# A state-space layer and a quantized FFN on eight cores: scan arithmetic moved from GpSimd to VectorE, and one ScalarE step moved within its slot

**Profiler page.** How to read it: one execution, slowest core, us unless ns; L and a number is a source line. 1 busy time by engine, 2 the same in 40 slices (tenths; PEclk the granted TensorE clock), 3 DMA queues, 4 the chain that set the end, 5 groups by cost and what they waited for, 6 DMA issues and landing times.

```text
span 2508.7 us, 26353 instructions; the slowest of 8 cores (2500.3 to 2508.7 us)
## 1 busy us (share of the span) xinstructions
PE 2124.4 (85%) x10668; PEld 1037.6 (41%) x10668; DVE 694.3 (28%) x1327; ACT 538.6 (21%) x608; POOL 161.1 (6%) x253
## 2 busy tenths in 40 slices
PE   0566536659999999999797799999999999988993
PEld 0465513324444444444343344444444444433431
DVE  5547768731111111110101103121212122011015
ACT  2565514551010101014212201101010101322111
POOL 0200130010000000000000000000000000000000
PEclk9877755579999999999898899999999999999997
DMA  2343216652222121215213302333323334122127
GB/s 68 118 152 135 85 57 212 218 150 86 78 74 84 67 84 67 84 68 199 103 47 103 136 1 104 132 128 124 131 96 110 118 134 159 47 78 78 47 98 250
DMA packets 51580, 270.21 MB, mean 108 GB/s; under 512 B 6146, under 2 KB 6146, under 8 KB 34818
## 3 DMA queue, kind: packets, MB, share of 16 engines
q0 software_dynamic: 30528, 146.81, 16.4%
q1 hardware_dynamic: 20356, 117.51, 13.7%
q10 hardware_dynamic: 576, 4.19, 0.4%
HBM read 151.58 MB, written 47.71 MB: 79 GB/s over the span
## 4 chain that ended last, share of the span: by engine, by line
PE 79%; DVE 7%; ACT 5%; DMA 4%; issue 3%; POOL 1%; DVEq 0%; SPq 0%; ACTq 0%; POOLq 0%
PE pB L829 12%; PE pA L829 12%; PE pA L839 12%; PE pA L903 11%; PE pD L839 6%; PE pC L839 6%; PE pB L903 5%; PE pD L903 3%; PE pC L903 3%; ACT arena L581 2%; DMA ysp<-arena 1%; DMA xntsp<-arena 1%; DVE arena L1242 1%; PE pB L715 1%; PE pC L724 1%
## 5 line engine op out<-in xcount | busy, mean ns | idle before, releaser
L903 PE MATMUL pA<-arena 128*128 128x512 bf16 x1232 | 325.6, 385 | 19.9 <-DVE arena L1246 16.4
L829 PE MATMUL pB<-arena 128*128 128x512 bf16 x1408 | 312.9, 381 | 5.5 <-ACT arena L624 5.5
L829 PE MATMUL pA<-arena 128*128 128x512 bf16 x1376 | 306.3, 381 | 4.5 <-DVE arena L1246 4.5
L839 PE MATMUL pA<-arena 128*128 128x512 bf16 x1376 | 304.0, 379 | 0.0
L903 PE MATMUL pB<-arena 128*128 128x512 bf16 x616 | 188.5, 386 | 30.4 <-DVE arena L1246 30.4
L829 PEld LDWEIGHTS pB<-arena 128*128 128x128 bf16 x1408 | 138.2, 98 | 173.0 <-issue 8.3
L829 PEld LDWEIGHTS pA<-arena 128*128 128x128 bf16 x1376 | 135.3, 98 | 168.7 <-issue 8.0
L1210 DVE TENSOR_SCALAR arena<-pA,arena 128x512 bf16<-128x512 f32 x88 | 62.0, 746 | 504.3 <-PE pA L839 472.3
L839 PEld LDWEIGHTS pA<-arena 128*128 128x128 bf16 x1376 | 134.1, 97 | 162.8
L903 PEld LDWEIGHTS pA<-arena 128*128 128x128 bf16 x1232 | 121.8, 99 | 173.7 <-issue 34.9
L1242 DVE TENSOR_TENSOR arena<-pA,arena 128x512 f32<-128x512 f32 x32 | 21.7, 680 | 576.9 <-PE pA L903 525.6
(11 more groups left out here) (221 smaller groups left out, 1907.2 us busy)
## 6 DMA issues: line engine op xcount, KB each, us to landing
arena<-wg POOLq DMA_DIRECT2D x88, 512.0 KB, 3.5
arena<-wu POOLq DMA_DIRECT2D x88, 512.0 KB, 4.3
arena<-u SPq DMA_DIRECT2D x32, 1024.0 KB, 6.7
arena<-wd POOLq DMA_DIRECT2D x16, 1408.0 KB, 5.9
arena<-wd POOLq DMA_DIRECT2D x8, 2816.0 KB, 11.3
arena<-uprev SPq DMA_DIRECT2D x16, 1024.0 KB, 5.7
x1sp<-arena SPq DMA_DIRECT2D x16, 1024.0 KB, 4.6
arena<-x1sp SPq DMA_DIRECT2D x16, 1024.0 KB, 10.2
```

The source lines that it names most:

```text
L829: C.inc(t.matmul(gps[tg], wgbuf[par][:, kt * 128:(kt + 1) * 128], xnt[:, kt * TH + tg * 512: kt * TH + (tg + 1) * 512], start=(kt == 0), s ...
L839: C.inc(t.matmul(ups[tg], wubuf[par][:, kt * 128:(kt + 1) * 128], xnt[:, kt * TH + tg * 512: kt * TH + (tg + 1) * 512], start=(kt == 0), s ...
L903: C.inc(t.matmul(PS2[ti], Hbuf[:, hb * TH + ti * 128: hb * TH + (ti + 1) * 128], wsrc[:, wof * 512:(wof + 1) * 512], start=(hb == 0), stop ...
```

**Starting point.**

| | before |
|---|---|
| median of 3 runs | 2582.45 us (2511.28 to 2727.51) |
| the profiled execution | 2510.24 us |
| its span (slowest core; the eight: 2500.3 to 2508.7) | 2508.7 us |
| PE busy | 2124.4 us (85%) |
| DVE busy | 694.3 us (28%) |
| ACT busy | 538.6 us (21%) |
| POOL busy | 161.1 us (6%) |
| first pass over 32 tiles, about 75 to 320 us, granted clock | 0.72 to 0.79 |
| scans and rotation back, 320 to 350 us | PE busy 0.48 us of 30 |
| output stage, about 350 to 560 us, granted clock | 0.55 to 0.76 |
| first half's gate and up products, 560 to 1160 us | PE busy 598.27 us of 600, clock 1.00 |

**Reference program.**

```python
# layer norm, then the state-space part, for each of 32 complex channels
lam_re = -(softplus(Lambda_unconstrained_re) + EPS + NEG_BIAS)
Lam_bar = exp((lam_re + 1j * Lambda_im) * exp(log_Delta[:32]))
B_bar = ((Lam_bar - 1.0) / Lam)[:, None] * (B_re + 1j * B_im)
Bu = einsum('bld,nd->bln', layernorm(x), B_bar)
xs = associative_scan(a = Lam_bar, b = Bu, axis=1)     # x_t = Lam_bar x_(t-1) + Bu_t
y = 2.0 * real(einsum('bln,dn->bld', xs, C_re + 1j * C_im)) + D * layernorm(x)
x = x + layernorm(y)
# layer norm, then a gated FFN with 8-bit weights (hidden size 5632)
gate = silu(qlinear(layernorm(x), wq_gate, s_gate)); up = qlinear(layernorm(x), wq_up, s_up)
x = x + layernorm(qlinear(gate * up, wq_down, s_down))
```

**Patch.** Two things are changed. First, GpSimd's arithmetic around the scan goes to VectorE: the two weighted power tables (now written to PSUM, one slot each), the small arithmetic on the carried state, the filling of the decay tile, and the three operations that rotate the imaginary part back. The products and sums over the first 16 tiles were in VectorE's slots 22 to 29 and are now in slots 21 to 28. Second, in ScalarE's slots of the output stage `xnapply` of tile sl-5 goes behind `yev` of tile sl.

```diff
--- before.py
+++ after.py
@@ -149,8 +149,6 @@
     drow_f = vf32(64, 2048)[0:1, :]
     sdrow = vf32(72, 2048)[0:1, :]
     drow_bf = vbf(80, 2048)[0:1, :]
-    cosp_s = vf32(64, 2048)[0:NCH, :]
-    sinp_s = vf32(72, 2048)[0:NCH, :]
 
     ubuf = [vf32(96, 2048), vf32(104, 2048), vf32(84, 2048)]
     t1ntmp = [vbf(112, 2048), vbf(116, 2048)]
@@ -426,41 +424,6 @@
                                   channel_multiplier=1), "g",
                   mark=("g_ddiag" if kd == 15 else None))
 
-        C.wait(g, "s_rpow")
-        C.wait(g, "s_tables")
-        C.wait(g, "t_drep")
-        C.wait(g, "t_sdrep")
-        C.wait(g, "s_dbf")
-        C.inc(g.tensor_tensor(cosp_s[:, :], cosT[:, :], rp_v[:, :],
-                              ALU.mult), "g")
-        C.inc(g.tensor_tensor(sinp_s[:, :], sinT[:, :], rp_v[:, :],
-                              ALU.mult), "g", mark="g_rpdone")
-        C.wait(g, "v_reds")
-        C.inc(g.tensor_tensor(c_sr, c_t1, c_t2, ALU.add), "g")
-        C.inc(g.tensor_tensor(c_si, c_t3, c_t4, ALU.subtract), "g")
-        C.selfwait(g, "g")
-        C.inc(g.tensor_tensor(c_t1, cosT[:, T - 1:T], c_sr, ALU.mult), "g")
-        C.inc(g.tensor_tensor(c_t2, sinT[:, T - 1:T], c_si, ALU.mult), "g")
-        C.inc(g.tensor_tensor(c_t3, sinT[:, T - 1:T], c_sr, ALU.mult), "g")
-        C.inc(g.tensor_tensor(c_t4, cosT[:, T - 1:T], c_si, ALU.mult), "g")
-        C.selfwait(g, "g")
-        C.inc(g.tensor_tensor(c_cre, c_t1, c_t2, ALU.subtract), "g")
-        C.inc(g.tensor_tensor(c_cim, c_t3, c_t4, ALU.add), "g")
-        C.selfwait(g, "g")
-        C.inc(g.memset(bt_re[:, :], 1.0), "g")
-        C.wait(g, "s_r")
-        C.selfwait(g, "g")
-        C.inc(g.tensor_scalar(bt_re[:, :], bt_re[:, :], c_r, None,
-                              ALU.mult), "g", mark="g_carry")
-        C.wait(g, "v_scans")
-        C.inc(g.tensor_tensor(cosp_s[:, :], cosT[:, :], tB[:, :],
-                              ALU.mult), "g")
-        C.inc(g.tensor_tensor(sinp_s[:, :], sinT[:, :], tA[:, :],
-                              ALU.mult), "g")
-        C.selfwait(g, "g")
-        C.inc(g.tensor_tensor(xs_im[:, :], cosp_s[:, :], sinp_s[:, :],
-                              ALU.add), "g", mark="g_scan_im")
-
         for hb in (0, 1):
             wkey = "d_w" if hb % 2 == 0 else "d_w2"
             C.wait(g, f"ymm_{11 + hb}")
@@ -584,15 +547,6 @@
                         pBbf[:, 512 * gq:512 * (gq + 1)], AF.Copy), "s",
                         mark=(f"t1nTs_{k}" if gq == 3 else None))
         for sl in range(NT + 7):
-            k = sl - 5
-            if 0 <= k < NT:
-                C.wait(s, f"xlnc_{k}")
-                if k >= 1:
-                    C.wait(s, f"xntr_{k-1}")
-                C.inc(s.activation(xnbuf[:, :], x1buf[k % 3][:, :],
-                                   AF.Identity, scale=rsx_p[k % 2],
-                                   bias=nmx_p[k % 2]), "s",
-                      mark=f"xnapply_{k}")
             k = sl
             if 0 <= k < NT:
                 C.wait(s, f"ymm_{k}")
@@ -603,6 +557,15 @@
                         ybuf_p[k % 3][:, 512 * gq:512 * (gq + 1)],
                         pA[:, 512 * gq:512 * (gq + 1)], AF.Copy), "s",
                         mark=(f"yev_{k}" if gq == 3 else None))
+            k = sl - 5
+            if 0 <= k < NT:
+                C.wait(s, f"xlnc_{k}")
+                if k >= 1:
+                    C.wait(s, f"xntr_{k-1}")
+                C.inc(s.activation(xnbuf[:, :], x1buf[k % 3][:, :],
+                                   AF.Identity, scale=rsx_p[k % 2],
+                                   bias=nmx_p[k % 2]), "s",
+                      mark=f"xnapply_{k}")
             k = sl - 1
             if 0 <= k < NT:
                 C.wait(s, f"yaggr_{k}")
@@ -747,7 +710,6 @@
                       mark=(f"xntr_{k}" if kt == 15 else None))
 
         C.wait(t, "v_scan_done")
-        C.wait(t, "g_scan_im")
         C.wait(t, "v_sdrep")
         for i in range(NT):
             if i >= 1:
@@ -1063,20 +1025,48 @@
                 C.selfwait(v, "v")
                 C.inc(v.bn_aggr(mv_p[j % 2], statbuf[:, :]), "v",
                       mark=f"aggr_{j}")
-            r = sl - 22
-            if 0 <= r < 8:
-                if r == 0:
-                    C.wait(v, "g_rpdone")
-                C.selfwait(v, "v")
-                if r % 2 == 0:
-                    w2 = (cosp_s, sinp_s, cosp_s, sinp_s)[r // 2]
-                    bb = (bu_re_p, bu_im_p, bu_im_p, bu_re_p)[r // 2]
-                    C.inc(v.tensor_tensor(prod_ps, w2[:, :], bb[:, :],
-                                          ALU.mult), "v")
-                else:
-                    dst = (c_t1, c_t2, c_t3, c_t4)[r // 2]
-                    C.inc(v.reduce_sum(dst, prod_ps, axis=AX.X), "v",
-                          mark=("v_reds" if r == 7 else None))
+            c = sl - 19
+            if c == 0:
+                C.wait(v, "s_rpow")
+                C.inc(v.tensor_tensor(cosp_ps, cosT[:, :], rp_v[:, :],
+                                      ALU.mult), "v")
+            elif c == 1:
+                C.inc(v.tensor_tensor(sinp_ps, sinT[:, :], rp_v[:, :],
+                                      ALU.mult), "v")
+            elif c in (2, 4, 6, 8):
+                a, bb = ((cosp_ps, bu_re_p), (sinp_ps, bu_im_p),
+                         (cosp_ps, bu_im_p), (sinp_ps, bu_re_p))[(c - 2) // 2]
+                C.selfwait(v, "v")
+                C.inc(v.tensor_tensor(prod_ps, a, bb[:, :], ALU.mult), "v")
+            elif c in (3, 5, 7, 9):
+                dst = (c_t1, c_t2, c_t3, c_t4)[(c - 3) // 2]
+                C.selfwait(v, "v")
+                C.inc(v.reduce_sum(dst, prod_ps, axis=AX.X), "v")
+            elif c == 10:
+                C.selfwait(v, "v")
+                C.inc(v.tensor_tensor(c_sr, c_t1, c_t2, ALU.add), "v")
+                C.inc(v.tensor_tensor(c_si, c_t3, c_t4, ALU.subtract), "v")
+            elif c == 11:
+                C.selfwait(v, "v")
+                C.inc(v.tensor_tensor(c_t1, cosT[:, T - 1:T], c_sr,
+                                      ALU.mult), "v")
+                C.inc(v.tensor_tensor(c_t2, sinT[:, T - 1:T], c_si,
+                                      ALU.mult), "v")
+                C.inc(v.tensor_tensor(c_t3, sinT[:, T - 1:T], c_sr,
+                                      ALU.mult), "v")
+                C.inc(v.tensor_tensor(c_t4, cosT[:, T - 1:T], c_si,
+                                      ALU.mult), "v")
+            elif c == 12:
+                C.selfwait(v, "v")
+                C.inc(v.tensor_tensor(c_cre, c_t1, c_t2, ALU.subtract), "v")
+                C.inc(v.tensor_tensor(c_cim, c_t3, c_t4, ALU.add), "v")
+            elif c == 13:
+                C.selfwait(v, "v")
+                C.inc(v.memset(bt_re[:, :], 1.0), "v")
+            elif c == 14:
+                C.selfwait(v, "v")
+                C.inc(v.tensor_scalar(bt_re[:, :], bt_re[:, :], c_r, None,
+                                      ALU.mult), "v")
             k = sl - 4
             if 0 <= k < NTOT:
                 C.wait(v, f"bu_{k}")
@@ -1088,8 +1078,6 @@
             if 16 <= k < NTOT:
                 i = k - 16
                 ci = slice(i * 128, (i + 1) * 128)
-                if k == 16:
-                    C.wait(v, "g_rpdone")
                 C.selfwait(v, "v")
                 C.inc(v.tensor_tensor(qtmp[:, 0:128], cosT[:, ci],
                                       bu_re_m[:, ci], ALU.mult), "v")
@@ -1107,19 +1095,25 @@
                 C.inc(v.tensor_tensor(btim_ps[:, ci], qtmp[:, 0:128],
                                       qtmp[:, 128:256], ALU.subtract), "v")
 
-        C.wait(v, "g_carry")
         C.selfwait(v, "v")
         C.inc(v.tensor_tensor_scan(tA[:, :], bt_re[:, :], btre_s[:, :],
                                    c_cre, ALU.mult, ALU.add), "v")
         C.inc(v.tensor_tensor_scan(tB[:, :], bt_re[:, :], btim_ps, c_cim,
-                                   ALU.mult, ALU.add), "v", mark="v_scans")
+                                   ALU.mult, ALU.add), "v")
         C.selfwait(v, "v")
         C.inc(v.tensor_tensor(tC[:, :], cosT[:, :], tA[:, :], ALU.mult), "v")
         C.inc(v.tensor_tensor(bt_re[:, :], sinT[:, :], tB[:, :], ALU.mult),
               "v")
         C.selfwait(v, "v")
         C.inc(v.tensor_tensor(xs_re[:, :], tC[:, :], bt_re[:, :],
-                              ALU.subtract), "v", mark="v_scan_done")
+                              ALU.subtract), "v")
+        C.selfwait(v, "v")
+        C.inc(v.tensor_tensor(tC[:, :], cosT[:, :], tB[:, :], ALU.mult), "v")
+        C.inc(v.tensor_tensor(bt_im[:, :], sinT[:, :], tA[:, :], ALU.mult),
+              "v")
+        C.selfwait(v, "v")
+        C.inc(v.tensor_tensor(xs_im[:, :], tC[:, :], bt_im[:, :], ALU.add),
+              "v", mark="v_scan_done")
 
         for sl in range(NT + 5):
             k = sl - 2
```

**Outcome.** The edit saved 0.62% of the run time.

| | before | after |
|---|---|---|
| median of 26 runs each | 2511.47 us | 2492.97 us |
| profiled execution | 2510.24 us | 2494.7 us |
| its span, slowest core | 2508.7 us (core 5) | 2493.2 us (core 3) |
| ratio after / before, 95% interval | | 0.9938 (0.9918 to 0.9958) |
| DVE busy | 694.3 us | 700.6 us |

The kernel became faster by 0.6%, and the interval leaves out 1. Some executions of either kernel are disturbed and longer (two of the three behind the 2582.45 us ahead of the change were), so the ratio compares the means of the undisturbed ones alone; by their medians (2510.1 us before, 2492.0 after) it would be 0.9928, which lies inside the interval.

The account below looks back on a forecast made before the run. Ahead of the FFN no engine was taken as full and stages hand straight on, so savings reach the end; 5.5 - 3 + 16 = 18.5 us off 2510 gave 2492 us, range 2481 to 2512.

Parts of the forecast that it names:

- A step of 9.4 us for nine tiles, 16 us gained: Output stage from tile 6: with the eviction first, VectorE limits; period 11.20 to about 9.4 us, nine periods give 16 us.
- The end of the stage, paced by the spill of the transposed tiles, only moves earlier: End of the output stage, before the FFN: spills of transposed tiles pace it; it only moves earlier, no separate size given.
- The rotation behind the scans, 5.5 us: Behind the scans: six operations in a row on VectorE take about 14 us, ending near 343.7 instead of 349.2; 5.5 us gained.
- Two more full slots in the first pass, 3 us lost: First pass: two more slots carry a product at full VectorE load, 8.27 us against about 7, plus small arithmetic; 3 us lost.
- The other side: Output stage: VectorE's addition waits for xnapply, now 2 us later; nine tiles lose 18 us, total about 2526 us.

**Why the prediction was right.**

The prediction was 2492 us, and the median is 2493.0, with a ratio of 0.9938 (0.9918 to 0.9958). The forecast added up 18.5 us: 5.5 gained behind the scans, 3 lost in the first pass, 16 gained in the output stage. By the medians of eight cores the same terms measured 5.8, -3.1 and 13.4, together 16.1 us. That the two medians of 26 runs differ by 18.5 us too is luck: the ratio gives 15.6 us, and the term for the output stage was 2.6 us too large.

**The main cause.** It is the move of `xnapply` behind the eviction in ScalarE's stream. With that move alone the kernel's ratio was 0.9945 (0.9924 to 0.9967), against 0.9938 for the whole change. Before, one step of the output stage was a series: output product and transposes on TensorE, `xnapply`, then the eviction that frees PSUM for the next product, 11.2 to 11.4 us. ScalarE ran `xnapply` first, which had to wait for the transposes, and so held back an eviction whose input had been ready for 3.8 us. With the eviction first it runs beside the transposes. VectorE, which idled up to 1.97 us in each step, then idled 0.15 us in most, and the step took 9.55 us in most. From the first output product to the FFN's first activation the time fell from 211.2 to 197.8 us, 13.4 us; with the move alone, by 13.6 us.

**A step of 9.4 us for nine tiles, 16 us gained: right in mechanism, too large in size.** VectorE did become the limit, but its step was 9.65 us on average, and the stretch in which TensorE's series had set the pace was eight of its steps: from its addition of tile 5 to that of tile 13 it took 90.9 us before and 77.2 after, 8 x 1.71 = 13.7 us. The last eviction of y came 20.0 us earlier, which is more than the stage gained: the eviction now runs ahead of VectorE (its steps behind tiles 5 and 6 took 7.7 and 8.5 us), and an eviction that runs ahead shortens no chain behind it. VectorE's addition of tile 13 came 13.2 us earlier.

**"The end of the stage, paced by the spill of the transposed tiles, only moves earlier": right, nearly.** From the eviction of transposed tile 8, the first that is spilled, to the FFN's first activation it is 62.8 us before and 63.0 after, and its start moved by 13.6 us. Counted from the last eviction of y, the end looks 6.6 us longer (53.7 to 60.3), but about 4 of these are the boundary moving: one `xnapply` more behind it (2.1 us) and 1.7 us more of waiting for VectorE. The waits for spills grew by 2.3 us, from 15.7 to 18.0. The first spill was slower after the change, 10.4 to 12.8 us to landing over the cores where the slowest spill took 7.1 to 8.5 before, and held back tile 9 (5.91 us on the slowest core); part of it was regained in the next such wait (0.91 us, against 3.21 on the slowest core before). What the forecast passed over is how much lay in this pacing: the changed kernel with a second staging tile had no such wait, took 13.2 us less in that stretch, and its ratio was 0.9876 (0.9858 to 0.9893).

**The rotation behind the scans, 5.5 us: right, 5.8 measured.** Scan start to first output product fell from 29.08 to 23.29 us. With this piece alone moved, it fell by as much, and the ratio was 0.9970 (0.9959 to 0.9982).

**Two more full slots in the first pass, 3 us lost: right as far as it can be read.** The scans start 3.1 us later. With the two gaining edits and GpSimd kept for the first pass, they start 1.8 us ahead of the changed kernel's, and the median was 2489.67 us, 3.3 us less. The cores of one program spread over 4 to 6 us there and the intervals of the two ratios overlap, so 2 to 3 us is the safe figure.

**The other side** was that VectorE's addition, which needs `xnapply` done, would wait an eviction longer each time, 18 us in all. It didn't: it idled 0.15 us before the addition. ScalarE came to `xnapply` 2 us later than the eviction, but the eviction began 7 us ahead of the addition (435.46 and 442.57 us), so both were done in time.

**What to carry to other kernels.**

In an engine's instruction stream, put first what frees another engine (the eviction of a PSUM tile that the next product needs), and behind it what has to wait for that engine anyway; read it from the bracket of the row: an engine that idles for TensorE just ahead of an eviction whose input is ready is holding it back. Measure a gain where the stage ends, and not at the instruction that was moved: here the eviction came 20.0 us earlier and the work behind it 13 to 14. Look too for single buffers that are waited for in step after step: ScalarE idled 15.7 us for one staging tile before the change and 18.0 after it, and a second tile of 4 KB for each partition took 13.2 us off the changed kernel. And move work between engines for what they do to each other, not for their busy time: VectorE gained work, and the stretch behind the scans got 5.8 us shorter.

**What the runs showed of the hardware.**

VectorE and GpSimd didn't slow each other evenly; they took turns. Timeline of the kernel before, core 5:

```profile
329.54 2.28 DVE L1117 TENSOR_TENSOR arena<-arena 32x2048 f32<-32x2048 f32 x1
329.58 6.59 POOL L456 TENSOR_TENSOR arena<-arena 32x2048 f32<-32x2048 f32 x1 [41.78 <-DVE arena L1114]
331.75 6.57 DVE L1118 TENSOR_TENSOR arena<-arena 32x2048 f32<-32x2048 f32 x1
336.14 6.53 POOL L458 TENSOR_TENSOR arena<-arena 32x2048 f32<-32x2048 f32 x1
338.42 6.39 DVE L1121 TENSOR_TENSOR arena<-arena 32x2048 bf16<-32x2048 f32 x1
342.81 6.36 POOL L461 TENSOR_TENSOR arena<-arena 32x2048 bf16<-32x2048 f32 x1
```

The first operation of VectorE, 0.04 us ahead, took its 2.28 us as if alone. GpSimd's took 6.59 us, which is that 2.28 plus 4.3, near the 4.49 us that the same kind of operation took in the first pass. VectorE's second, L1118, took 6.57 us, which is a wait of 4.3 and its own 2.28. So the stretch cost the sum of both engines' work, 3 x 2.28 + 3 x 4.3 = 19.7 us, and six operations on VectorE cost 13.8 (331.84 to 345.67 in the kernel after). That they took turns is worked out from these durations; the trace shows only when each operation started and ended.

The Trainium skill's page "SBUF — State Buffer", section "Who interferes with whom", says that a VectorE instruction with two inputs in SBUF contends with a GpSimd instruction that reads SBUF, that the contention is an exclusive lock, and that the order of issue decides who blocks. The trace agrees in order (VectorE started 0.04 us ahead and wasn't slowed) and in size (19.7 us by the sum, 19.6 from 329.54 to 349.17). The same section says that a VectorE instruction with at most one input in SBUF doesn't contend, outside the modes that use both ports, and the trace agrees here too, again before, core 5:

```profile
70.75 4.49 POOL L434 TENSOR_TENSOR arena<-arena 32x2048 f32<-32x2048 f32 x1 [3.43 <-PE pA L703]
73.04 2.47 DVE L1060 BATCH_NORM_STATS2 arena<-arena 128x6 f32<-128x512 f32 x4
```

The statistics took 2.47 us for four with GpSimd's multiplication beside them, and 2.47 us without it (in the kernel after, where GpSimd had no arithmetic at 233.81 us).
